# A mixture-of-experts kernel: bf16 pieces split by TensorE products, and one table for both slots in half of the dispatch

**Trace summary.** How to read it: one execution, slowest core, us unless ns; L and a number is a source line. 1 busy time by engine, 2 the same in 40 slices (tenths; PEclk the granted TensorE clock), 3 DMA queues, 4 the chain that set the end, 5 groups by cost and what they waited for, 6 DMA issues and landing times.

```text
span 134.6 us, 2531 instructions
## 1 busy us (share of the span) xinstructions
PE 109.4 (81%) x828; PEld 79.6 (59%) x828; DVE 63.9 (47%) x129; ACT 43.2 (32%) x77; POOL 62.6 (47%) x66
## 2 busy tenths in 40 slices
PE   0597787594979999999999999999999999991000
PEld 0133355251326666688888888888888888880000
DVE  2300125969790645593423232327652313999622
ACT  4000021223007756641355555555555541000000
POOL 8300005034887787777000687100047877877730
PEclk9999997555799999999999999999999999999555
DMA  2999999998389943498386477634467778678651
GB/s 76 365 398 408 414 422 414 400 442 326 121 262 316 410 143 112 116 177 170 99 197 190 145 217 212 211 123 150 161 196 225 213 208 239 205 220 212 180 173 40
DMA packets 21867, 31.32 MB, mean 233 GB/s; under 512 B 7456, under 2 KB 17952, under 8 KB 21344
## 3 DMA queue, kind: packets, MB, share of 16 engines
q1 hardware_dynamic: 11952, 15.89, 34.0%
q0 software_dynamic: 2672, 8.33, 20.0%
q10 hardware_dynamic: 7232, 6.95, 16.4%
HBM read 18.45 MB, written 11.47 MB: 222 GB/s over the span
## 4 chain that ended last, share of the span: by engine, by line
PE 46%; POOL 15%; DMA 13%; DVE 9%; issue 8%; SPq 5%; POOLq 1%; ACT 0%
PE y_ps L567 25%; POOL fin L373 15%; DMA x_cols<-xT_dram 9%; PE z_ps L551 5%; PE z_ps L519 4%; PE z_ps L554 4%; PE sh_ps L465 3%; SPq L282 3%; DMA fin<-expert_rows,slot_i 2%; DVE y_sb L747 2%; DMA expert_rows<-y_sb 2%; PE route_ps L479 1%; PE sh_ps L479 1%; SPq L286 1%; POOLq L83 1%
## 5 line engine op out<-in xcount | busy, mean ns | idle before, releaser
L567 PE MATMUL y_ps<-wdec_region,squares 128*128 x212 | 51.2, 386 | 0.0
L373 POOL DMA_INDIRECT fin<-expert_rows,slot_i x32 | 30.9, 966 | 35.0 <-DMA expert_rows<-y_sb 25.8
L567 PEld LDWEIGHTS y_ps<-wdec_region,squares 128*128 128x128 f32 x212 | 38.4, 191 | 4.3 <-issue 0.2
L797 DVE SCALAR_TENSOR_TENSOR squares<-z_ps,relus 128x512 f32<-128x512 f32 (+1 forms) x27 | 18.4, 680 | 30.8 <-ACT relus L637 30.8
L362 POOL DMA_INDIRECT t_sorted<-t_pieces,slot_i x24 | 24.7, 1030 | 10.1 <-issue 7.0
L644 ACT ACTIVATE y_sb<-y_ps 128x512 f32<-128x512 f32 (+1 forms) x27 | 15.9, 589 | 16.7 <-PE y_ps L567 16.7
L637 ACT ACTIVATE relus<-z_ps 128x512 f32<-128x512 f32 (+1 forms) x27 | 15.9, 590 | 14.7 <-ACT y_sb L644 8.5
L551 PE MATMUL z_ps<-xt,w_major 128*128 128x128 bf16 x106 | 15.9, 220 | 0.0
L554 PE MATMUL z_ps<-xt,w_minor 96*128 96x128 bf16 x106 | 15.9, 220 | 0.0
L401 PE MATMUL sh_ps<-wdec_region,mu_sb 128*32 128x257 f32 x120 | 9.5, 442 | 6.1 <-DVE mu_sb L683 4.7
L551 PEld LDWEIGHTS z_ps<-xt,w_major 128*128 x106 | 10.2, 98 | 4.5 <-issue 3.4
(11 more groups left out here) (91 smaller groups left out, 91.4 us busy)
## 6 DMA issues: line engine op xcount, KB each, us to landing
expert_rows<-y_sb ACTq DMA_DIRECT2D x25, 256.0 KB, 2.6
wdec_region<-wdec_dram SPq DMA_DIRECT2D x7, 514.0 KB, 7.1
x_cols<-xT_dram SPq DMA_DIRECT2D x4, 512.0 KB, 11.6
w_sb<-w_dram SPq DMA_DIRECT2D x2, 1024.0 KB, 16.2
wdec_region<-w_dram POOLq DMA_DIRECT2D x1, 2048.0 KB, 13.0
w_sb<-xrows_dram SPq DMA_DIRECT2D x1, 2048.0 KB, 11.5
out_dram<-fin SPq DMA_DIRECT2D x16, 128.0 KB, 2.0
t_sorted<-xs POOLq DMA_DIRECT2D x1, 736.0 KB, 7.6
```

Source lines behind the costliest of these rows:

```text
L373: nc.gpsimd.indirect_dma_start(out=fin[:, j, c, :], out_offset=None, in_=y_dram[g], in_offset=bass.IndirectOffsetOnAxis(ap=slot_i[:, c, j: ...
L567: last = mm(y_ps[:, n % 2, t * D:(t + 1) * D], squares[:, n % HRING, t, k * P:(k + 1) * P], w2_in[:, bass.ds(e, 1), k * D:(k + 1) * D].rea ...
L797: stt(squares[:, n % HRING, 0:count, :], z_ps[:, at_:at_ + count, 0:KD * P], 0.0, relus[:, n % 2, 0:count, :], ALU.max, ALU.mult).then_inc ...
```

**Timings so far.**

| what | value |
|---|---|
| time, median of 3 runs | 136.77 us (136.76 to 137.9) |
| time of the profiled execution | 136.44 us |
| its span | 134.6 us |
| PE busy | 109.4 us (81%) |
| DVE busy | 63.9 us (47%) |
| ACT busy | 43.2 us (32%) |
| POOL busy | 62.6 us (47%) |
| the last chain, by engine | PE 46%, POOL 15%, DMA 13%, DVE 9%, issue 8% |

**Reference program.**

```python
U = (mu @ W_dec + b_dec).reshape(B, IN_DIM + 1, K)          # K = 30
param = einsum('bik,kj->bij', U, V)
y = einsum('bsd,bde->bse', x, param[:, :-1, :]) + param[:, -1, :][:, None, :]

logits = einsum('btd,ed->bte', y, gate_w)
_, idx = top_k(logits + lb_bias, 2)
w = sigmoid(take_along_axis(logits, idx, axis=-1)); w = w / (sum(w) + 1e-06)
hidden = square(relu(einsum('nd,ehd->neh', y, w1)))          # 8 experts
expert_out = einsum('neh,edh->ned', hidden, w2)
moe_out = einsum('ned,ne->nd', expert_out, we)               # we: w at the two chosen experts
shared = einsum('bth,dh->btd', square(relu(einsum('btd,hd->bth', y, cfc))), cproj)
out = x + moe_out + shared
```

**Modification.**

- t: the middle piece is now subtracted straight to bf16 on VectorE; the low piece comes from TensorE, which puts t into a second bank and subtracts the high and middle pieces there with a matrix of minus ones on the diagonal; ScalarE copies it out.
- vw: it is worked on in two halves, and w1 is loaded in four parts rather than two. The subtractions of the pieces are products with the identity and the minus-identity on TensorE; ScalarE copies each piece out. The pieces go to DRAM in six writes in place of three. The order of the loads into the tables changes.
- Dispatch: token tiles 0 and 1 keep one table for each slot. Token tiles 2 and 3 get one table for both slots: ScalarE forms |2i - (s0+s1)| for all slots i, and VectorE compares it with |s0-s1|. Six products in place of eight.
- GpSimd issues the clearing writes of the sorted tiles after the third part of w1 has landed, not after x, and the load of w2 after the fourth.
- A token's combine waits for its first gather ahead of its first half, and for its second ahead of its second half, not for both at first. The point at which the two early shared units run is now a name with the same value, 7.

```diff
@@ -57,6 +57,8 @@
 SHARED_EARLY = 2
+SHARED_AT = G_T0[1] // 2
+W1_PARTS = 4
 SHARED_ORDER = (0, 1, 2, 3, 4, 5, 6, 7)
...
@@ -138,9 +142,12 @@
         w2_in = wreg[:, 0:E * KD * D].rearrange("p (e d) -> p e d", e=E)
-        t_rest = relus[:, 1, :, :].rearrange("p t h -> p (t h)")
-        vw_rest = squares[:, 0, :, :].rearrange("p t h -> p (t h)")
+        vwf = squares[:, 2, :, :].rearrange("p t h -> p (t h)")
         hot = y_sb[:, :, :, :].bitcast(BF16).rearrange("p r t d -> p (r t d)").rearrange("p (i n) -> p i n", i=2)
+        away = [relus[:, :, :, :].bitcast(F16).rearrange("p r t d -> p (r t d)")[:, 0:NTA * P],
+                squares[:, 0:2, :, :].bitcast(F16).rearrange("p r t d -> p (r t d)")[:, 0:NTA * P]]
+        plain_j, both_j = tuple(range(NC // 2)), tuple(range(NC // 2, NC))
+        minus = sb("minus_ident", [P, P], BF16)
 
...
@@ -158,12 +165,15 @@
         vg_ps = y_ps[:, 0, 0:E]
-        vw_ps = y_ps[:, 0, :]
+        vw_ps = (y_ps[:, 0, 0:H], z_ps[:, 0, 0:H])
+        vw_mid_ps = (z_ps[:, 1, 0:H], sh_ps[:, 0:H])
+        vw_lo_ps = (z_ps[:, 2, 0:H], y_ps[:, 1, 0:H])
+        rows_lo_ps = y_ps[:, 1, :]
         u_ps = y_ps[:, 1, 0:KD * BATCH * LANE]
         ub_ps = y_ps[:, 1, KD * BATCH * LANE:KD * BATCH * LANE + 1]
         shared_vw_ps = y_ps[:, 1, 0:H]
         rows_ps = sh_ps
-        totals_ps = sh_ps[:, 0:CT * E]
+        totals_ps = z_ps[:, 3, 0:CT * E]
 
...
@@ -286,30 +301,34 @@
             sp.dma_start(pack16[:, :], small16).then_inc(small16_loaded, 16)
+            for i in range(W1_PARTS):
+                part = slice(i * E // W1_PARTS, (i + 1) * E // W1_PARTS)
+                sp.dma_start(w1_sb[:, part, :], w1[:, part, :]).then_inc(w1_loaded[i], 16)
+            sp.dma_start(w1_sb[:, E, :], w1[:, E, :]).then_inc(shared_w1_loaded, 16)
+
+            def write_pieces(i, r):
+                sp.dma_start(vw_dram[i, :, :, r * H:(r + 1) * H].rearrange("g k x -> (g k) x"),
+                             wp[:, i, r * H:(r + 1) * H]).then_inc(vw_written[i], 16)
+
+            def load_pieces(i, table, at_, lanes):
+                for n in range(at_, at_ + lanes):
+                    sp.dma_start(table[n * LANE:(n + 1) * LANE, :, :].rearrange("k (g r) h -> k g (r h)", r=VWR),
+                                 vw_dram[i].rearrange("g k x -> k g x")).then_inc(w_loaded, 16)
+
             for r in range(VWR):
-                sp.dma_start(w1_sb[:, r * VG:(r + 1) * VG, :], w1[:, r * VG:(r + 1) * VG, :]).then_inc(w1_loaded[r], 16)
-            sp.dma_start(w1_sb[:, E, :], w1[:, E, :]).then_inc(shared_w1_loaded, 16)
-
-            def write_pieces(i):
-                sp.dma_start(vw_dram[i].rearrange("g k x -> (g k) x"), wp[:, i, :]).then_inc(vw_written[i], 16)
-
-            def load_pieces(i):
-                sp.wait_ge(vw_written[i], 16)
-                for table, lanes in ((wa, WA_LANES), (wb, WB_LANES)):
-                    for at_, piece in enumerate(lanes):
-                        if piece == i:
-                            sp.dma_start(table[at_ * LANE:(at_ + 1) * LANE, :, :].rearrange("k (g r) h -> k g (r h)", r=VWR),
-                                         vw_dram[i].rearrange("g k x -> k g x")).then_inc(w_loaded, 16)
-
-            sp.wait_ge(vw_hi, 1)
-            write_pieces(0)
-            sp.wait_ge(vw_mid, 1)
-            write_pieces(1)
-            load_pieces(0)
-            sp.wait_ge(vw_lo, 1)
-            write_pieces(2)
-            load_pieces(1)
-            load_pieces(2)
+                sp.wait_ge(vw_hi, r + 1)
+                write_pieces(0, r)
+                sp.wait_ge(vw_mid, r + 1)
+                write_pieces(1, r)
+                sp.wait_ge(vw_lo, r + 1)
+                write_pieces(2, r)
+            sp.wait_ge(vw_written[0], 16 * VWR)
+            load_pieces(0, wa, 0, 3)
+            sp.wait_ge(vw_written[1], 16 * VWR)
+            load_pieces(1, wa, 3, 1)
+            load_pieces(1, wb, 1, 2)
+            sp.wait_ge(vw_written[2], 16 * VWR)
+            load_pieces(2, wb, 0, 1)
             sp.dma_start(w2_shared[:, :], w2[:, E, :]).then_inc(shared_w2_loaded, 16)
...
@@ -341,19 +360,18 @@
             nc.gpsimd.memset(xs[:, :, :].bitcast(F32), 0.0).then_inc(xs_zero, 1)
-            pool.wait_ge(x_loaded[CT - 1], 16)
             pool.wait_ge(xs_zero, 1)
+            pool.wait_ge(w1_loaded[W1_PARTS - 2], 16)
             for g in range(1, GROUPS):
                 a = G_T0[g] - NTA
                 pool.dma_start(sorted_dram[g].rearrange("(p t) k -> p t k", p=P), xs[:, a:a + G_TILES[g], :]).then_inc(cleared, 16)
             pool.wait_ge(decoded, WG)
+            pool.wait_ge(w1_loaded[W1_PARTS - 1], 16)
             pool.dma_start(w2_in, w2[:, 0:E, :]).then_inc(w2_loaded, 16)
-            pool.wait_ge(t_rest_ready, 1)
+            pool.wait_ge(t_hi_copied, 1)
+            pool.wait_ge(t_hi2_copied, 1)
             pool.wait_ge(t_mid_copied, 1)
-            nc.gpsimd.tensor_tensor(t16[:, :, 2, :], t_rest.rearrange("p (j k) -> p j k", k=LANE),
-                                    t16[:, :, 1, :], ALU.subtract).then_inc(t_lo_ready, 1)
             pool.wait_ge(t_lo_ready, 1)
-            pool.wait_ge(t_hi2_copied, 1)
             pool.wait_ge(cleared, 16 * (GROUPS - 1))
...
@@ -441,6 +459,9 @@
             last.then_inc(rows_done, 1)
+            pe.wait_ge(ub_ready, 1)
+            for t in range(CT):
+                mm(rows_lo_ps[:, t * P:(t + 1) * P], t_sb[:, t * P:(t + 1) * P], ident, start=(t == 0), stop=False)
 
...
@@ -449,13 +470,34 @@
 
-            def expert_vw(r):
+            def t_minus(i):
+                mm(rows_lo_ps.rearrange("p (j k) -> p j k", k=LANE), minus[:, :], t16[:, :, i, :], start=False, stop=(i == 1))\
+                    .then_inc(t_less, 1)
+
+            def expert_vw(i):
+                pe.wait_ge(w1_loaded[i], 16)
                 vt32 = col("VT32").rearrange("p (k l) -> p k l", k=KD)
                 for k in range(KD):
-                    for g in range(VG):
-                        last = mm(vw_ps[g * LANE:(g + 1) * LANE, r * H:(r + 1) * H], vt32[:, k, :],
-                                  w1_sb[:, r * VG + g, k * H:(k + 1) * H], start=(k == 0), stop=(k == KD - 1))
+                    for at_ in range(i * E // W1_PARTS, (i + 1) * E // W1_PARTS):
+                        r, g = divmod(at_, VG)
+                        last = mm(vw_ps[r][g * LANE:(g + 1) * LANE, :], vt32[:, k, :],
+                                  w1_sb[:, at_, k * H:(k + 1) * H], start=(k == 0), stop=(k == KD - 1))
                 last.then_inc(vw_done, 1)
+
+            def vw_minus_hi(r):
+                half = slice(r * H, (r + 1) * H)
+                pe.wait_ge(vw_copied, r + 1)
+                mm(vw_mid_ps[r], ident, vwf[:, half], start=True, stop=False)
+                mm(vw_lo_ps[r], ident, vwf[:, half], start=True, stop=False)
+                pe.wait_ge(minus_ready, 1)
+                pe.wait_ge(vw_hi, r + 1)
+                mm(vw_mid_ps[r], minus[:, :], wp[:, 0, half], start=False, stop=True).then_inc(vw_less_hi, 1)
+                mm(vw_lo_ps[r], minus[:, :], wp[:, 0, half], start=False, stop=False)
+
+            def vw_minus_mid(r):
+                half = slice(r * H, (r + 1) * H)
+                pe.wait_ge(vw_mid, r + 1)
+                mm(vw_lo_ps[r], minus[:, :], wp[:, 1, half], start=False, stop=True).then_inc(vw_less_mid, 1)
 
...
@@ -480,19 +522,26 @@
 
-            pe.wait_ge(ub_ready, 1)
-            pe.wait_ge(w1_loaded[0], 16)
+            pe.wait_ge(t_even, CT // 2)
+            pe.wait_ge(t_odd, CT // 2)
             expert_vw(0)
-
+            pe.wait_ge(minus_ready, 1)
+            pe.wait_ge(t_hi_copied, 1)
+            pe.wait_ge(t_hi2_copied, 1)
+            t_minus(0)
+            expert_vw(1)
+            vw_minus_hi(0)
+            expert_vw(2)
             pe.wait_ge(small16_loaded, 16)
-            pe.wait_ge(t_rest_ready, 1)
-            pe.wait_ge(t_hi2_copied, 1)
             pe.wait_ge(mask_ready, 1)
             for b in range(CT):
                 js = G_J[BLOCK_GROUP[b]]
                 for j in js:
                     last = mm(totals_ps[:, b * E:(b + 1) * E], ones, mask16[:, j, :], start=(j == js[0]), stop=(j == js[-1]))
             last.then_inc(totals_done, 1)
+            vw_minus_mid(0)
+            pe.wait_ge(t_mid_copied, 1)
+            t_minus(1)
             pe.wait_ge(sigmoid_done, 1)
...
@@ -505,23 +554,24 @@
 
-            pe.wait_ge(w1_loaded[1], 16)
-            expert_vw(1)
-
+            expert_vw(3)
             pe.wait_ge(t_lo_ready, 1)
-            pe.wait_ge(t_even, CT // 2)
-            pe.wait_ge(t_odd, CT // 2)
-            for i in range(2 * NC):
+            vw_minus_hi(1)
+
+            hot_tiles = [j for j in plain_j for c in range(2)] + list(both_j)
+            for i, j in enumerate(hot_tiles):
                 pe.wait_ge(hot_ready, i + 1)
-                c, j = i % 2, i // 2
                 for b in range(NQA):
                     w = XQ[b][2] * P
```

(106 more changed lines are left out.)

**Outcome.** The edit cost 4.6% of the run time.

The changed kernel takes 142.87 us (median of 4 runs, 142.20 to 143.71) against 136.87 us before: a ratio of 1.0457, 95% interval 1.0410 to 1.0503. The forecast was 135.6 us, at most 137.5. Where runs of one kernel lie over 1.5% above its fastest, the ratio leaves them out.

The account below looks back on a forecast made before the run. Bound: the end of the one-hot products plus the tail after the last gather. Dispatch 0.5 to 1.8 us plus tail 0.5 gave 1.0 to 2.3 us off 136.77; leaning to the smaller end, 135.6 us, range 134.2 to 137.5.

Parts of the forecast that it names:

- So what counts is when the eight one-hot products end.: Front of the kernel: TensorE is busy without a break from dispatch on, so the products' end (41.5 us before) sets the time.
- The dispatch's own sum: Dispatch: starts near 34.5 us, takes about 6.5 instead of 9.5, ends at 41.0, or near 39.7 if full clock returns.
- the block totals: TensorE before dispatch: totals move from 26.97 to near 28.9 us at half clock; only 0.6 us later at full clock.
- The two distance maps: ScalarE in dispatch: about 1.6 us each, behind the last piece copy; they set the last one-hot table.
- the 6.00 us of twenty dispatch products: TensorE's dispatch row before the change: twelve products at half clock cost 0.43 us each, those at full clock 0.21.
- The low clock: TensorE before the totals: added products may bring full clock back, ending dispatch 1.8 us earlier rather than 0.5.
- The tail: After the last gather: the first combine (0.50 us) no longer waits for the second gather, saving 0.5 us.
- The way to the other side: Low clock stays, scatters and last minor pieces come late, first expert layer starts 2 us late: 138.3 us; slower 0.12.

**Why the prediction was wrong.**

**Main cause.** The change made the kernel 6.0 us slower (142.87 against 136.87 us) because the first expert layer had to wait for its weight tables. They were complete at 44.9 us, not at 42.3. The bulk transfers (GpSimd's clearing writes and the 2 MB load of w2) are issued 4.7 us later and end later, and the write of the high pieces of vw, which all table loads stand behind, does not land before they end. When that write was issued hardly matters:

| bulk issued | high piece's last write issued | w2 landed | high piece landed | tables complete |
|---|---|---|---|---|
| late (the change) | 33.60 | 37.7 | 38.3 | 44.9 |
| late, w1 in two parts | 29.80 | 37.4 | 38.3 | 44.5 |
| late, old splitting | 30.81 | 36.7 | 37.0 | 44.1 |
| late, shared products first | 31.55 | 37.0 | 37.6 | 43.7 |
| late, three whole writes | 31.45 | 36.8 | 37.1 | 43.1 |
| early (before) | 30.80 | 35.0 | 35.3 | 42.3 |
| early, new splitting | 31.21 | 35.2 | 35.8 | 42.1 |
| early, new splitting, shared products first | 31.54 | 34.7 | 35.5 | 41.4 |
| early, old splitting, six tables | 29.62 | 34.8 | 35.1 | 41.7 |
| before, with six tables | 30.52 | 35.0 | 35.3 | 42.9 |

(Of w2's 16 completion records in the changed kernel's trace one is missing; 37.7 is the last of the others.) In all ten traces the write lands 0.25 to 0.8 us after w2. The packets show why. In the changed kernel three piece writes were issued between 28.39 and 31.74 us; from 28.4 to 33.4 us GpSimd's queue moved 182 packets (1.80 MB) and SyncE's queue, which carries the pieces, 14; the three writes together have 384 packets of 512 bytes.

What it cost, by kernels that differ in one thing:

- GpSimd's issue points put back took 2.0 to 2.5 us off in three pairs of kernels: 142.87 to 140.58 us (medians; one of the four runs took 137.91), 140.59 to 138.59 with the old splitting, 141.75 to 139.30 with the shared products first.
- The old splitting of vw put back took 2.3 us off (142.87 to 140.59), and 2.0 with the early issues (140.58 to 138.59).
- With both back, 138.59 us are left, a ratio of 1.0123 to the kernel before. Its trace has a wait of 2.31 us for the tables and the half clock behind it.

So of the 6.0 us some 2.3 are the later bulk transfers, some 2.3 go with the new splitting of vw (1.9 of them stand ahead of the gathers, see below), and the rest fits the half clock in the trace of the last of these kernels.

On the completion, the Trainium skill, "DMA: Bandwidth & Descriptors", section "Queues, rings and completion order", says that a DMA's semaphore increment "lands only after every earlier write from that SDMA engine, across its queues". The times above agree with it, but in this case it was not the report alone that was late: with 14 packets moved in 5 us, most of the data was still waiting. Whether the clearing writes or the load of w2 matter more, no run here separates; both were moved together.

**"So what counts is when the eight one-hot products end."** This is the step that failed. The start of the expert layers was taken to be set by the dispatch, which was read off a chain in which the two arrive almost together: before, TensorE was ready at 42.39 us, and the last table load, issued at 39.0 us, took 3.3 us, so it landed at 42.3 us. There was 0.1 us of slack. With only the six tables put into the kernel before, the dispatch ended 1.1 us earlier and nothing was gained: 138.16 against 136.87 us, ratio 1.0124 (1.0057 to 1.0191).

**The dispatch's own sum** (an end between 39.7 and 41.0 us) was fair. In traces of the changed kernel with GpSimd's issues put back and with the shared products moved, it ended at 39.7 and 40.1 us; the tables came later than that in both. In the changed kernel's own trace it ended at 42.10 us, as the half clock held from 19 to 25 us there and the block totals came at 30.4, not 28.9 us. From start to end the dispatch took 6.7 us, and 6.5 were forecast. Three terms were off. Three quarters of vw's expert product stand ahead of the totals, not two, and each took 1.06 us at full clock, since it has two lanes side by side and not four. The copy of t into the second bank, 1.9 us at half clock and 1.06 at full, was left out. So with the full clock the totals came 1.0 to 1.4 us later than before, in the traces with w1 in four parts, and 0.6 were forecast. The two distance maps took 1.9 us each, not 1.6. The forecast also read the 6.00 us of twenty dispatch products before the change as twelve at half clock; eight of 0.43 us and twelve of 0.21 add up to it.

**The low clock** was thought of only before the dispatch, where more work on TensorE was to bring it back; the clock was at 1.00 from 26 to 32 us in all six traces with the new splitting of vw, and at 0.50 before the change. That the added work did it is not shown: it was at 1.00 there in one of the traces with the old splitting, too. Its larger effect was on the other side: after 2.06 us of idle time at 43 us the clock fell to half, and 2.4 us were lost by the row write of pair 18, the last of group 1. The kernel that kept only the splitting of t, the six tables and the combine shows the same size: it started the expert layers 0.5 us earlier than the kernel before and was 1.9 us later at that row write. The Trainium skill, "TensorE: Matmul & The Clock Gate", section "What's actually happening", says: "the default state is throttled, and activity releases the throttle"; the granted clock of 0.50 and 1.00 in these stretches, and the fall after the idle time, agree; one idle time of 1.77 us, with the six tables alone, brought no fall.

**The tail** (0.5 us for the first half of the combine off the path) came as forecast: from the last gather to the end of the last combine 3.83 us before, 3.28 us after. It was given back by the output write, 2.2 us before and 2.8 after.

**The way to the other side** was named, with late scatters and late minor pieces, at 138.3 us. It had the size of the wait right: a start 2 us late, measured 2.6. It left out the half clock after the wait (2.4 us) and the later landing before the gathers (1.9 us). It also had the reasons wrong. The scatters waited for the slot numbers, not for the clearing writes. And not the low pieces, which are written last, held the tables up, but the high pieces, whose write ended with the bulk.

**The last 1.9 us.** Of the 6.8 us, 1.9 are between the issue of group 1's last row write and the first gather: 3.0 us before, 4.9 after. It was 3.0 us in all four kernels with the old splitting of vw, and 4.1 to 5.2 us in all six with the new one. Writing whole rows, three writes for six, left it at 4.96 us. The traces show where it arises. The completion of this write comes in 16 parts, and 15 of them came 2.13 to 2.15 us after the issue in all ten traces. In the four kernels with 3.0 us the last part came with them; in the six others it came 1.1 to 2.2 us later (at 105.37 us after the change, the others by 103.47). In each of these six a 16 KB packet of the instruction queue started 0.6 to 1.9 us after the issue, while the write was under way (from 102.24 to 103.87 us after the change). In the four others it started 2.3 to 4.3 us after the issue, when the write had landed. Before the change that packet met a later write, issued at 98.51 us, which nobody waited for: that one's last part came at 102.08 us, the rest by 100.65. So the 1.9 us have most likely nothing to do with the pieces: a load of instructions came at another place of the program. No run moved that load alone, so this stays a reading.

**Open.** Why the clock fell behind idle times of 1.68 us and more but not behind one of 1.77 us is not known. Nor is it known what the clock did in the run of 137.91 us with early issues, since that run has no trace.

**What to carry to other kernels.**

Before counting a shorter stretch as gained, look for the transfer that lands just before the engine is ready, and write down its slack; here it was 0.1 us, and a product chain shortened by 1.1 us gained nothing. A bulk load that is needed only some 10 us after it lands can still decide when a small write beside it is served, so moving it can be a change on the critical path. An idle gap ahead of a dense stretch of TensorE can cost more than its length: here about 2.1 us of wait and 2.4 us of half clock. And when a wait for a transfer grows with no change to that transfer, look at its completion in parts: one late part of 16 points to something else that shared the way for a moment.

**What the runs showed of the hardware.**

- A write of 64 KB, issued while bulk loads were under way, took 8.44 us to be reported done when issued at 29.80 us and 4.70 us when issued at 33.60 us. It landed 0.8 and 0.6 us after the bulk load in these two traces. In 5 us of the latter 14 packets of the small writes' queue were moved, and 182 of the bulk's.
- In ten traces, a write of 256 KB landed 2.15 us after its issue when no instruction packet ran meanwhile (four), and 3.25 to 4.35 us after it when one did (six); the difference was in one of its 16 completion parts.
- Idle gaps of 1.68, 2.06 and 2.31 us ahead of the expert layers were followed by half clock; a gap of 1.77 us was not. The gap's length alone does not tell.
- With two groups of columns side by side a pass of vw's expert product is about as slow at full clock (8 passes in 1.06 us) as with four groups at half clock (16 passes in 1.94 us). At full clock with four groups 16 passes took 1.07 us.
- ScalarE took 1.89 us for 128x1920 in f16.
